# Alignment table of a language-model tower: three blocks instead of five, shifted scores, a lag of three rows

## The chip, the cores and the metric

The kernel runs on one core of one Trainium2 chip. The metric is the device time of one execution in microseconds (us); the median of several executions counts. The profiled execution, from which every row below is taken, is one more execution with its own time.

## The reference, cut to what matters

The tower has three layers: a soft Needleman-Wunsch alignment of 32 pairs of token sequences (128 by 128 cells each), attention, and a mixture of experts. Only the first is touched. Its output is the gradient of the alignment's value by the scores, that is, the posterior of each cell, computed from a forward and a backward table.

```python
# V[i,j] = theta[i-1,j-1] + logsumexp(V[i-1,j-1], V[i-1,j]+A, V[i,j-1]+A)
def step(carry, d):
    prev, prev2 = carry
    ...
    diag = jnp.concatenate([neg1, prev2[:-1]])
    up = jnp.concatenate([neg1, prev[:-1]]) + A
    left = prev + A
    v = jax.nn.logsumexp(jnp.stack([diag, up, left]), axis=0)
    new = jnp.where(valid, th + v, NEG)
    return ((new, prev), None)
...
zx = jnp.take(W_embed, x, axis=0) @ W_proj + b_proj
zy = jnp.take(W_embed, y, axis=0) @ W_proj + b_proj
theta = jnp.einsum('bid,bjd->bij', zx, zy)
A = merged @ W_gap + b_gap[0]
aln = jax.vmap(jax.grad(nw_value, argnums=0))(theta, A)
```

## The kernel before, in words

The scores are computed on TensorE, written to DRAM and read back row by row into TH, so that the 128 partitions hold 32 pairs, two directions (forward, backward) and two halves of the 128 columns (H = 64). The right half runs SKEW = 2 rows behind the left one, hence STEPS = 130 rows. After that the engines walk the table row by row.

The logarithm is split in two. A *gauge* M is the table with the maximum in place of the logsumexp; a *linear* table X holds the correction as plain numbers. For each row s:

- VectorE, `best_from_above` (L1366): the larger of diagonal plus n2a (minus twice the gap) and up, into PSUM; n2a is a per-partition pointer operand. `best_of_row` (L1383): the maximum scan along the row, which gives the gauge row M (semaphore s_row).
- GpSimd, `gauge` (L1199): N = M + TH; then `differences` (L1208): the four differences of neighbouring gauge cells, into C3.
- ScalarE, `coefficients` (L959): the exponentials of these differences into PSUM, in two instructions, as the diagonal one needs the bias n2a (L964, 64 elements) and the other two don't (L965, 128 elements).
- VectorE, `weigh` (L1374): the linear row above, multiplied by two of the coefficients; `sum_of_row` (L1395): the scan that gives the linear row.
- ScalarE, `to_right_half` (L979): copies the last cell of the left half's rows to the right half (the edge copy, L977), after the scan of the row. Every six or seven rows `copy_rows` (L967) copies linear rows out of XP into X (L972), from where SP stores them.

The order of each engine is written out by hand. On VectorE, step k runs `best_from_above(k)`, `weigh(k - LAG)`, `best_of_row(k)`, `sum_of_row(k - LAG)`, with LAG = 4 (L1405). On ScalarE, step e runs `to_right_half(e)`, `coefficients(e - 2)`, then a linear copy if one is due (L1001). On GpSimd, the gauge of row s stands ahead of the differences of row s - 1 (L1218). The table is cut into five blocks of 26 rows. At the end of a block the linear rows drain (LAG steps without a scan), four small instructions (L1428 to L1435) move the exponent of the linear row into the gauge, and the next block starts.

SP's queue holds the score stores and loads (five pieces of 26 rows, the first cut at row FIRST = 11), then the stores of finished gauge and linear rows block by block, the last block in pieces (LAST), and at the end the loads of the first four pairs for the posterior. ScalarE issues the last linear stores itself and then computes the logarithm (L1016). The posterior's first product is at L1468.

Of the kernel before, what the change touches and what calls it, by code (L numbers as in the profile page):

```python
# [5 lines left out]
def tower(nc, tok_x, tok_y, we_t, w_proj, b_proj, w_gap, b_gap, iota66, wqk_pl, wv_bd, w_m, w_g, w_up, v_up, w_down,  # L6
# [10 lines left out]
    ROWS = 26  # L17
    BLKS = 5
    STEPS = ROWS * BLKS
    SKEW = 2  # L20
    FIRST = 11
    LAG = 4
    PITCH = ROWS + 2
    RT = BLKS * PITCH
    RING = 3 * ROWS
    NEG = -100000000.0
    X0 = 2.0 ** -60
    LN2 = 0.6931471805599453
    LNX0 = 60.0 * LN2
    EXPONENT, MANTISSA, ONE = 0x7F800000, 0x007FFFFF, 1 << 23  # L30
    X0_BITS = (127 - 60) * ONE

    ctx = ExitStack()
    with ctx:
# [85 lines left out]
        D = al("D", [128, 4 * H + 2 * RT * (H + 1) + PITCH * PAIRS + (STEPS + RING + 4 * ROWS) * H])  # L120
        at, parts = 0, []
        for shape in ((2, 2 * H), (RT, H + 1), (RT, H + 1), (PITCH, PAIRS), (STEPS, H), (RING, H), (ROWS, 4, H)):
# [8 lines left out]
        free = D[:, at - (RING + 4 * ROWS) * H:at]  # L131
# [116 lines left out]
        s_th = [sem(f"s_th{c}") for c in range(BLKS)]  # L248
# [9 lines left out]
        s_diff = sem("s_diff")  # L258
        s_coef = sem("s_coef")
        s_ren = sem("s_ren")  # L260
        s_lst = [sem(f"s_lst{c}") for c in range(BLKS)]
# [8 lines left out]
        s_thw = [sem(f"s_thw{c}") for c in range(BLKS)]  # L270
# [92 lines left out]
        def span(c, h):  # L363

            lo, hi = max(c * ROWS, SKEW * h), min((c + 1) * ROWS, T + SKEW * h)
            return lo, hi
# [7 lines left out]
        def slot_of(i, r):  # L374

            return i * PITCH + r

# [14 lines left out]
        def edge_rows(e):  # L392

            of_m = e + 1 if e + 1 < ROWS else None
            of_x = e - LAG if 1 <= e - LAG < ROWS else None
            return of_m, of_x

        m_edge, x_edge, edges = {}, {}, 0
        for i in range(BLKS):
# [3 lines left out]
            for e in range(ROWS + LAG):  # L403
                edges += 1
                of_m, of_x = edge_rows(e)
# [72 lines left out]
        def store_rows(eng, c, first, end, gauge=True, linear=True, last=False):  # L478

            for h in range(2):  # L480
                lo, hi = span(c, h)
                lo, hi = max(lo, c * ROWS + first), min(hi, c * ROWS + end)
                if lo >= hi:
                    continue
                at = slot_of(c, lo - c * ROWS + 1)
# [10 lines left out]
        LAST = (0, 12, 19, ROWS - SKEW, ROWS)  # L496
        PARTS = [(0, 7, 13, 20, ROWS)] * (BLKS - 1) + [LAST]

        def copied(i, rows):

            return 4 * i + sum(a < rows for a in PARTS[i][:-1])
        stored = [128] * (BLKS - 1) + [32 * sum(max(span(BLKS - 1, h)[0], (BLKS - 1) * ROWS + a)
                                                < min(span(BLKS - 1, h)[1], (BLKS - 1) * ROWS + b)
                                                for a, b in zip(LAST, LAST[1:]) for h in range(2))]

        @block.sync
        def _(sp):
# [13 lines left out]
            def load_costs(c, first):  # L521
                for h in range(2):
                    lo, hi = span(c, h)
                    lo = max(lo, c * ROWS + first)
# [9 lines left out]
            store_costs(FIRST, ROWS, s_thw[0])  # L534
            sp.wait_ge(s_thw[0], 32)
            load_costs(0, FIRST)
            for c in range(1, BLKS):
                store_costs(c * ROWS, min((c + 1) * ROWS, T), s_thw[c])
# [3 lines left out]
            for c in range(BLKS - 1):  # L542
                sp.wait_ge(s_gauge, ROWS * (c + 1))
                sp.wait_ge(s_copied, copied(c, ROWS))
                store_rows(sp, c, 0, ROWS)
            def gauge_rows(first, end):

                sp.wait_ge(s_gauge, STEPS - ROWS + end)
                store_rows(sp, BLKS - 1, first, end, linear=False, last=True)

            def linear_rows(first, end):

                sp.wait_ge(s_copied, copied(BLKS - 1, end))
                store_rows(sp, BLKS - 1, first, end, gauge=False)

            DONE = (BLKS - 1) * ROWS - SKEW
# [8 lines left out]
            sp.wait_ge(s_lst[BLKS - 2], stored[BLKS - 2])  # L565
# [7 lines left out]
            for c in range(BLKS - 1):  # L573
                sp.wait_ge(s_lst[c], stored[c])
            sp.wait_ge(s_glst, stored[BLKS - 1])
            for d, gauge in ((0, h0q[0]), (1, gb[0])):
                sp.dma_start(*rows_of_first(gauge, g_dram, d, False)).then_inc(s_ldq[0], 16)
            sp.wait_ge(s_lst[BLKS - 1], stored[BLKS - 1])
# [344 lines left out]
        def _(act):  # L923
# [16 lines left out]
            for h in range(2):  # L940
                lo, hi = span(0, h)
# [17 lines left out]
            def coefficients(i, k):  # L959

                s = i * ROWS + k
# [5 lines left out]
            def copy_rows(i, end):  # L967

                first = max(a for a in PARTS[i] if a < end)
                act.wait_ge(s_lin, i * ROWS + end)  # L970
                at = slot_of(i, first + 1)
                nc.scalar.activation(X[:, at:at + end - first, 1:H + 1], XP[:, first + 1:end + 1, 3::2],  # L972
# [6 lines left out]
            def to_right_half(i, e):  # L979

                of_m, of_x = edge_rows(e)
                if of_m is not None:
                    act.wait_ge(s_row, i * ROWS + of_m)
                    m, m_to = M[0:64, slot_of(i, of_m), H:H + 1], M[64:128, slot_of(i, of_m + SKEW), 0:1]
                if of_x is not None:
                    act.wait_ge(s_lin, i * ROWS + of_x)
# [8 lines left out]
            for i in range(BLKS):  # L995
# [5 lines left out]
                for e in range(ROWS + LAG):  # L1001
                    to_right_half(i, e)
                    if 0 <= e - 2 < ROWS:
                        coefficients(i, e - 2)
                    if i > 0 and e == 3:
                        copy_rows(i - 1, ROWS)
                    if e - LAG in PARTS[i][1:-1]:
                        copy_rows(i, e - LAG)
                    if i == BLKS - 1 and e - LAG == LAST[3]:
                        act.wait_ge(s_copied, copied(i, LAST[3]))  # L1010
                        store_rows(act, i, LAST[2], LAST[3], gauge=False)
            copy_rows(BLKS - 1, ROWS)
            act.wait_ge(s_copied, copied(BLKS - 1, ROWS))
            store_rows(act, BLKS - 1, LAST[3], LAST[4], gauge=False)
            act.wait_ge(s_zm, 2)
            nc.scalar.activation(lz[64:96, :], xz[64:96, :], ACT.Ln, scale=2.0 ** 60).then_inc(s_zl, 1)  # L1016
# [158 lines left out]
        def _(pool):  # L1175
# [23 lines left out]
            def gauge(s):  # L1199

                i, k = s // ROWS, s % ROWS
                pool.wait_ge(s_row, s + 1)
                if k == 0 and i > 2:
                    pool.wait_ge(s_lst[i - 3], stored[i - 3])
                pool.tensor_tensor(N[:, s % RING, :], cells(M, slot_of(i, k + 1), 1, H + 1), TH[:, s, :],  # L1205
                                   ALU.add).then_inc(s_gauge, 1)

            def differences(s):  # L1208

                i, k = s // ROWS, s % ROWS  # L1210
                m, n = M[:, slot_of(i, k), 0:H], N[:, s % RING, :]
                pool.wait_ge(s_gauge, s + 1)
                pool.tensor_tensor(C3[:, k, :, :].rearrange("p (r d) c -> p r d c", d=2),  # L1213
# [4 lines left out]
            for i in range(BLKS):  # L1218
                gauge(i * ROWS)
                for s in range(i * ROWS + 1, i * ROWS + ROWS):  # L1220
                    gauge(s)
                    differences(s - 1)
                differences(i * ROWS + ROWS - 1)
            for c in range(BLKS):
                pool.wait_ge(s_lst[c], stored[c])
            pool.wait_ge(s_glst, stored[BLKS - 1])
# [85 lines left out]
        def _(dve):  # L1312
# [52 lines left out]
            for i in range(BLKS):  # L1365
                def best_from_above(k):  # L1366
                    at = slot_of(i, k)
                    need(dve, s_row, i * ROWS + k)
# [493 lines left out]
```

## Time and profile before

| what | us |
|---|---|
| median of 3 runs | 622.25 (619.83 to 622.65) |
| span of the profiled execution | 642.8 |
| busy in it: PE, VectorE, ScalarE, GpSimd | 373.1, 448.4, 394.3, 303.5 |
| row scans L1392 and L1402, 130 each, busy | 44.2, 59.4 |
| differences L1213, 130, busy | 95.0 |

The engines are called PE (TensorE), DVE (VectorE), ACT (ScalarE), POOL (GpSimd) and SP (SyncE, which here only issues DMAs). An entry of the timeline gives the start in us from the span's start, the duration in us, the engine, the line, the operation, what it writes and reads with shapes, and in brackets the idle time of the engine before it and what ended it. All buffers of the alignment are parts of one tile, D; what lies in PSUM is called ps. The table's first scan is at 30.74 and its last at 176.48; attention and experts follow.

### The profile page before, as it was taken

To read this page: it belongs to the slowest core of one execution; us is meant where nothing else is said; L and a number is where in the kernel's file an instruction comes from. 1 tells how busy PE (TensorE), PEld (TensorE's weight loads), DVE (VectorE), ACT (ScalarE), POOL (GpSimd) and SP (SyncE) were. 2 spreads that over 40 slices of the span, in tenths; PEclk is the share of its full clock that TensorE was granted. 3 is DMA by queue.
4 is the path that set the end of the run, shared out by engine and by line. 5 is a ranking of instruction groups with operands and counts; after the bars stand their busy time and mean duration, and the time that the engine had idled before them with its cause. 6 is when DMAs were issued, how large, how long until landed. Compare 5 with 4: busy or idle time off the path is not lost.

```text
span 642.8 us, 14076 instructions
## 1 busy us (share of the span) xinstructions
PE 373.1 (58%) x3595; PEld 326.1 (51%) x3595; DVE 448.4 (70%) x1539; ACT 394.3 (61%) x1176; POOL 303.5 (47%) x478
## 2 busy tenths in 40 slices
PE   3300000000004787877797767998888789999990
PEld 2200000000002565665566557887887789988990
DVE  4499999999957679899977745667656234343662
ACT  3266666665724888898888925556544446555650
POOL 1097979797923112132365440343454545444331
PEclk9999999999999988888888879899999989999996
DMA  5279855141664333352010010111222221214544
GB/s 113 48 143 179 150 109 106 21 87 35 150 153 130 101 116 116 113 150 73 18 35 27 30 47 14 34 48 43 52 59 64 72 58 56 59 53 117 150 131 114
DMA packets 113292, 54.26 MB, mean 84 GB/s; under 512 B 57102, under 2 KB 108942, under 8 KB 113061
## 3 DMA queue, kind: packets, MB, share of 16 engines
q1 hardware_dynamic: 103758, 43.49, 29.0%
q0 software_dynamic: 4320, 8.47, 4.0%
q10 hardware_dynamic: 5136, 1.41, 1.0%
q8 instruction: 31, 0.51, 0.3%
q14 instruction: 47, 0.38, 0.2%
HBM read 29.61 MB, written 24.19 MB: 84 GB/s over the span
## 4 chain that ended last, share of the span: by engine, by line
PE 34%; DVE 27%; issue 12%; ACT 10%; POOL 5%; DMA 5%; another core or an unknown queue 2%; SPq 1%; ACTq 1%; DVEq 1%; POOLq 0%
PE ps L859 18%; PE ps L869 7%; DVE D L1392 5%; POOL D L1213 3%; ACT sq L1071 3%; DVE D L1380 3%; DVE D L1402 2%; DVE ps L1371 2%; PE ps L781 2%; DMA D<-in_tok_x 2%; DVE mn L1525 2%; POOL D L1205 1%; PE ps L791 1%; PE ps L787 1%
## 5 line engine op out<-in xcount | busy, mean ns | idle before, releaser
L859 PE MATMUL ps<-xcol,wspace 128*128 128x128 f32 x1136 | 144.1, 281 | 20.5 <-ACT xcol L1103 15.9
L859 PEld LDWEIGHTS ps<-xcol,wspace 128*128 128x128 f32 x1136 | 134.7, 194 | 25.0 <-ACT xcol L1103 19.0
L1732 DVE TENSOR_TENSOR sq<-sq,ps 128x512 f32<-128x512 f32 x71 | 48.8, 687 | 86.9 <-PE ps L859 43.5
L1253 POOL DMA_INDIRECT xd_dram<-pay,slot x64 | 62.5, 977 | 94.2 <-ACT sq L1109 66.6
L1292 POOL DMA_INDIRECT y_dram<-ybuf,dest x71 | 69.9, 984 | 74.3 <-ACT ybuf L1117 49.5
L1213 POOL TENSOR_TENSOR D<-D 128x256 f32<-128x256 f32 x130 | 95.0, 733 | 0.0
L731 PE MATMUL ps<-zdiag,ones_f 32*128 32x32 f32 x2 | 0.6, 405 | 160.9 <-DVE zdiag L1448 160.9
L731 PEld LDWEIGHTS ps<-zdiag,ones_f 32*128 32x128 f32 x2 | 0.5, 304 | 161.2 <-DVE zdiag L1448 161.2
L1071 ACT ACTIVATE sq<-sq,mn 128x128 f32<-128x128 f32 x256 | 78.0, 393 | 0.0
L869 PE MATMUL ps<-wdn,sq 128*128 x568 | 77.0, 280 | 1.7 <-ACT ybuf L1117 1.6
L1109 ACT ACTIVATE sq<-ps 128x512 f32<-128x512 f32 x71 | 42.3, 596 | 52.6 <-PE ps L859 52.5
L869 PEld LDWEIGHTS ps<-wdn,sq 128*128 128x128 f32 x568 | 70.2, 195 | 2.5 <-issue 2.3
L977 ACT ACTIVATE D<-D 64x2 f32<-64x2 f32 (+1 forms) x154 | 31.1, 202 | 53.4 <-DVE D L1392 42.3
L1205 POOL TENSOR_TENSOR D<-D 128x64 f32<-128x64 f32 x130 | 39.9, 307 | 47.1 <-DVE D L1392 46.3
L781 PE MATMUL ps<-eye_sb,sq 128*128 128x128 f32 x256 | 42.9, 322 | 32.5 <-DVE pt L1531 19.2
L1402 DVE TENSOR_TENSOR_SCAN D<-ps,D 128x128 f32<-128x128 f32 x130 | 59.4, 457 | 1.1 <-DVE D L1380 0.3
L781 PEld LDWEIGHTS ps<-eye_sb,sq 128*128 128x128 f32 x256 | 34.6, 166 | 45.9 <-issue 37.3
L1117 ACT ACTIVATE ybuf<-ps,rowgate 128x128 f32<-128x128 f32 x71 | 26.0, 366 | 41.8 <-PE ps L869 33.4
L1392 DVE TENSOR_TENSOR_SCAN D<-ps,D 128x64 f32<-128x64 f32 x130 | 44.2, 340 | 8.4 <-DMA D<-th_dram 7.7
L1525 DVE TENSOR_REDUCE mn<-sq 128x8 f32<-128x1024 f32 x32 | 38.8, 1212 | 13.9 <-ACT sq L1064 11.1
L1126 ACT ACTIVATE wspace<-wspace 128x512 f32 x71 | 44.7, 630 | 3.7 <-PE ps L859 0.7
L1749 DVE COPY wspace<-wspace 128x512 f32 x71 | 31.1, 438 | 20.6 <-issue 9.2
(223 smaller groups left out, 816.1 us busy)
## 6 DMA issues: line engine op xcount, KB each, us to landing
stage<-xd_dram SPq DMA_DIRECT2D x71, 65.0 KB
D<-th_dram SPq DMA_DIRECT2D x14, 208.0 KB, 5.0
g_dram<-D SPq DMA_DIRECT2D x14, 208.0 KB, 4.6
x_dram<-D SPq DMA_DIRECT2D x14, 208.0 KB, 4.7
wspace<-in_w_up SPq DMA_DIRECT2D x8, 256.0 KB, 3.9
wspace<-in_v_up SPq DMA_DIRECT2D x8, 256.0 KB, 4.8
wdn<-in_w_down SPq DMA_DIRECT2D x8, 256.0 KB, 5.1
out<-thf SPq DMA_DIRECT2D x8, 256.0 KB
```

Of the source, the lines that this page charges most:

```text
L781: last = nc.tensor.transpose(ps[:, 5 + h // 4, T * (h % 4):T * (h % 4) + T], sq[n % 3][:, T * h:T * h + T], eye_sb[:])
L859: m = nc.tensor.matmul(ps[:, 3 + half, T * n:T * n + T], w[:, T * n:T * n + T], xcol[c % 2], start=True, stop=True)
L869: m = nc.tensor.matmul(ps[:, 7, 0:E], hid[c % 2][:, T * n:T * n + T], wdn[:, bass.ds(e, 1), n, :].rearrange("p e n -> p (e n)"), start=(n ...
L1071: m = nc.scalar.activation(v, v, ACT.Exp, bias=mn[:, n % 3, h:h + 1], scale=-1.0)
L1205: pool.tensor_tensor(N[:, s % RING, :], cells(M, slot_of(i, k + 1), 1, H + 1), TH[:, s, :], ALU.add).then_inc(s_gauge, 1)
L1213: pool.tensor_tensor(C3[:, k, :, :].rearrange("p (r d) c -> p r d c", d=2), bass.AP(tensor=m.tensor, offset=m.offset, ap=[m.ap[0], [H + 1, ...
L1253: pool.indirect_dma_start(xd_dram, bass.IndirectOffsetOnAxis(slot[:, q, j, k:k + 1], 0), pay[q % 3][:, k, j, :], None).then_inc(s_sc[2 * k ...
L1292: pool.indirect_dma_start(y_dram, bass.IndirectOffsetOnAxis(dest[:, w:w + 1], 0), yrow[w], None, bounds_check=2 * NB * T - 1, oob_is_err=F ...
L1392: nc.vector.tensor_tensor_scan(row(M, at), above(k), TH[:, s, :], cells(M, at, 0, 1), ALU.max, ALU.subtract).then_inc(s_row, 1)
L1402: nc.vector.tensor_tensor_scan(XP[:, k + 1, 2:PAIRS], weights_of(s)[:, 2, :], U[:, k % 2, :], linear(k + 1, 0), ALU.mult, ALU.add).then_in ...
L1525: V_.tensor_reduce(mn[:, n % 3, :], sq[n % 3][:].rearrange("p (h s) -> p h s", s=T), AX.X, ALU.min).then_inc(s_mn, 1)
L1732: V_.tensor_tensor(hid[c % 2], act_up[c % 2], ps[:, 4, :], ALU.mult).then_inc(s_hid, 1)
```

## The change

1. Blocks of 43, 44 and 43 rows (BLOCKS) in place of five of 26. Scores are still loaded in five pieces (COSTS); rows are stored in six groups (GROUPS: 26, 17, 22, 22, 17, 26). The buffer of differences holds 16 rows, that of N 65 rows instead of 78, and the exponent offset of the linear table is 50 instead of 60.
2. LAG is 3 instead of 4.
3. Shifted scores: n2a is added to TH itself, once per row, by new ScalarE instructions of up to four rows (`shift_costs`). Then the diagonal needs no term of its own: `best_from_above` becomes a plain maximum without the pointer operand, and the three exponentials of a row become one instruction of 192 elements.
4. At the start of a block, GpSimd computes the first row's differences ahead of the second row's gauge.

```diff
-    ROWS = 26
-    BLKS = 5
...
+    GROUPS = (0, 26, 43, 65, 87, 104, 130)
...
+    COSTS = (0, 26, 52, 78, 104, 130)
...
+    BLOCKS = (0, 43, 87, 130)
...
-    LAG = 4
...
+    LAG = 3
...
-                nc.scalar.activation(w[:, 0, ::2], C3[:, k, 0, :], ACT.Exp, bias=n2a[:, 0:1]).then_inc(s_coef, 1)
-                nc.scalar.activation(w[:, 1:3, ::2], C3[:, k, 1:3, :], ACT.Exp).then_inc(s_coef, 1)
...
+                nc.scalar.activation(w[:, :, ::2], C3[:, s % CR, 0:3, :], ACT.Exp).then_inc(s_coef, 1)
+
+            def shift_costs(first):
+
+                k = SHIFTS.index(first)
+                if first == 0:
+                    act.wait_ge(s_first, 64)
+                if first == FIRST or first in COSTS[1:-1]:
+                    act.wait_ge(s_th[0 if first == FIRST else COSTS.index(first)], 64)
+                rows = TH[:, first:SHIFTS[k + 1], :]
+                nc.scalar.activation(rows, rows, ACT.Identity, bias=n2a[:, 0:1]).then_inc(s_shift, 1)
+
+            for first in SHIFTS[:-1]:
+                if first < AHEAD:
+                    shift_costs(first)
...
+        AHEAD = 4
+        bounds = (0, 2, FIRST) + COSTS[1:]
+        SHIFTS = [at for lo, hi in zip(bounds, bounds[1:]) for at in range(lo, hi, 4)] + [STEPS]
...
+        CUTS = (0, 7, 13, 20, 26, 32, 38, 43, 51, 58, 65, 73, 80, 87, 93, 99, 104, 116, 123, 128, 130)
...
-                for e in range(ROWS + LAG):
+                for e in range(rows_of(i) + LAG):
                     to_right_half(i, e)
-                    if 0 <= e - 2 < ROWS:
+                    if e < rows_of(i) and BLOCKS[i] + e + AHEAD in SHIFTS[:-1]:
+                        shift_costs(BLOCKS[i] + e + AHEAD)
+                    if 0 <= e - 2 < rows_of(i):
                         coefficients(i, e - 2)
...
+                if s in GROUPS:
+                    for c in range(NG):
+                        if s >= RING and s < GROUPS[c + 1] + RING and GROUPS[c] + RING < GROUPS[GROUPS.index(s) + 1]:
+                            pool.wait_ge(s_lst[c], stored[c])
...
-                gauge(i * ROWS)
-                for s in range(i * ROWS + 1, i * ROWS + ROWS):
+                gauge(BLOCKS[i])
+                differences(BLOCKS[i])
+                gauge(BLOCKS[i] + 1)
+                for s in range(BLOCKS[i] + 2, BLOCKS[i + 1]):
                     gauge(s)
                     differences(s - 1)
...
-                    nc.vector.scalar_tensor_tensor(above(k), cells(M, at, 0, H), n2a[:, 0:1], row(M, at),
-                                                   ALU.add, ALU.max).then_inc(s_above, 1)
+                    nc.vector.tensor_tensor(above(k), cells(M, at, 0, H), row(M, at), ALU.max).then_inc(s_above, 1)
...
-                    if s == 0:
-                        dve.wait_ge(s_first, 64)
-                    if s == FIRST or (k == 0 and i > 0):
-                        dve.wait_ge(s_th[i], 64)
+                    if s in SHIFTS:
+                        dve.wait_ge(s_shift, SHIFTS.index(s) + 1)
...
-                link(V_.scalar_tensor_tensor(xf[:], xf[:], 1.0 / X0, xb[:, :, ::-1], ALU.mult, ALU.mult))
+                link(V_.tensor_tensor(xf[:], xf[:], xb[:, :, ::-1], ALU.mult))
```

## Rows read from the trace of the kernel before

**Rows 1.** Busy time by stretch (us, instructions): the table's rows alone.

```profile
30.70:176.50 145.80, 0.00 (x0) 0.00 (x0) 142.31 (x526) 93.67 (x421) 125.83 (x257) 1.00 0.56 108
```

**Rows 2.** Timeline of one plain row and the start of the next two.

```profile
45.22 0.34 DVE L1392 TENSOR_TENSOR_SCAN D<-ps,D 128x64 f32<-128x64 f32 x1
45.48 0.46 DVE L1402 TENSOR_TENSOR_SCAN D<-ps,D 128x128 f32<-128x128 f32 x1
45.60 0.20 ACT L977 ACTIVATE D<-D 64x2 f32<-64x2 f32 x1 [0.39 <-DVE D L1392]
...
45.71 0.30 ACT L964 ACTIVATE ps<-D,n2a 128x64 f32<-128x64 f32 x1
45.85 0.27 DVE L1371 SCALAR_TENSOR_TENSOR ps<-D,n2a 128x64 f32<-128x64 f32 x1
45.91 0.72 POOL L1213 TENSOR_TENSOR D<-D 128x256 f32<-128x256 f32 x1
45.95 0.26 ACT L965 ACTIVATE ps<-D 128x128 f32<-128x128 f32 x1
46.03 0.28 DVE L1380 TENSOR_TENSOR D<-D,ps 128x128 f32<-128x128 f32 x1
46.23 0.34 DVE L1392 TENSOR_TENSOR_SCAN D<-ps,D 128x64 f32<-128x64 f32 x1
...
47.05 0.28 DVE L1380 TENSOR_TENSOR D<-D,ps 128x128 f32<-128x128 f32 x1
```

**Rows 3.** Timeline of VectorE at the boundary of blocks one and two.

```profile
55.33 0.34 DVE L1392 TENSOR_TENSOR_SCAN D<-ps,D 128x64 f32<-128x64 f32 x1
...
58.09 0.48 DVE L1402 TENSOR_TENSOR_SCAN D<-ps,D 128x128 f32<-128x128 f32 x1
...
58.93 0.48 DVE L1402 TENSOR_TENSOR_SCAN D<-ps,D 128x128 f32<-128x128 f32 x1
...
60.57 0.35 DVE L1392 TENSOR_TENSOR_SCAN D<-ps,D 128x64 f32<-128x64 f32 x1
...
62.99 0.35 DVE L1392 TENSOR_TENSOR_SCAN D<-ps,D 128x64 f32<-128x64 f32 x1
```

**Rows 4.** ScalarE's groups by line and shape: busy us, mean ns, idle before.

```profile
L1071 ACT ACTIVATE sq<-sq,mn 128x128 f32<-128x128 f32 x256 | 78.0, 393 | 0.0
...
L972 ACT ACTIVATE D<-D 128x448 f32<-128x448 f32 x9 | 5.5, 614 | 0.2
...
L972 ACT ACTIVATE D<-D 128x384 f32<-128x384 f32 x8 | 4.4, 555 | 0.2
```

**Rows 5.** Timeline: the table's ends and what lies around them.

```profile
30.74 0.35 DVE L1392 TENSOR_TENSOR_SCAN D<-ps,D 128x64 f32<-128x64 f32 x1 [7.69 <-DMA D<-th_dram]
...
35.83 1.88 SPq L527 DMA_DIRECT2D D<-th_dram  x4
...
176.48 0.34 DVE L1392 TENSOR_TENSOR_SCAN D<-ps,D 128x64 f32<-128x64 f32 x1
...
183.15 0.20 ACT L1016 ACTIVATE lz<-xz 32x1 f32<-32x1 f32 x1 [0.92 <-ACT D L972]
183.46 0.24 DVE L1448 SCALAR_TENSOR_TENSOR zdiag<-lz,mz,eye_sb 32x32 f32<-32x32 f32 x1 [2.12 <-ACT lz L1016]
...
188.38 0.68 DVE L1468 SCALAR_TENSOR_TENSOR xf<-xf,xb 128x512 f32<-128x512 f32 x1
```

**Rows 6.** Timeline of ScalarE where a linear copy meets the edge copy.

```profile
42.19 0.61 ACT L972 ACTIVATE D<-D 128x448 f32<-128x448 f32 x1
...
42.82 0.21 ACT L977 ACTIVATE D<-D 64x2 f32<-64x2 f32 x1
```

**Rows 7.** DMA issues by line: KB each, median us from issue to landing.

```profile
D<-th_dram SPq DMA_DIRECT2D x4, 120.0 KB, 3.3
```

**Rows 8.** Timeline where the maximum from above and the differences start together.

```profile
76.87 0.79 DVE L1371 SCALAR_TENSOR_TENSOR ps<-D,n2a 128x64 f32<-128x64 f32 x1
76.87 0.70 POOL L1213 TENSOR_TENSOR D<-D 128x256 f32<-128x256 f32 x1
```

More of the change, by code:

```diff
@@ L247, in tower @@
         s_thr = sem("s_thr")
-        s_th = [sem(f"s_th{c}") for c in range(BLKS)]
+        s_th = [sem(f"s_th{c}") for c in range(NC)]
         s_gap = sem("s_gap")
@@ L258, in tower @@
         s_diff = sem("s_diff")
+        s_shift = sem("s_shift")
         s_coef = sem("s_coef")
         s_ren = sem("s_ren")
-        s_lst = [sem(f"s_lst{c}") for c in range(BLKS)]
+        s_lst = [sem(f"s_lst{c}") for c in range(NG)]
         s_glst = sem("s_glst")
@@ L269, in tower @@
         s_tokx = [sem(f"s_tokx{k}") for k in range(2)]
-        s_thw = [sem(f"s_thw{c}") for c in range(BLKS)]
+        s_thw = [sem(f"s_thw{c}") for c in range(NC)]
         s_qkh = sem("s_qkh")
@@ L361, in cells, with span @@
             return t[:, s, lo:hi]
-        def span(c, h):
-            lo, hi = max(c * ROWS, SKEW * h), min((c + 1) * ROWS, T + SKEW * h)
+        def span(c, h, groups=GROUPS):
+            lo, hi = max(groups[c], SKEW * h), min(groups[c + 1], T + SKEW * h)
             return lo, hi
@@ L376, in slot_of, with slot_after, rows_of @@
             return i * PITCH + r
+        def slot_after(s):
+            i = max(i for i in range(BLKS) if BLOCKS[i] <= s)
+            return slot_of(i, s - BLOCKS[i] + 1)
+        def rows_of(i):
+            return BLOCKS[i + 1] - BLOCKS[i]
         def above(k):
@@ L495, in tower, with copied @@
         CHUNKS = 2 * NX
[L496 to L504, printed above, removed]
+        LAST = (0, 12, 19, STEPS - GROUPS[-2] - SKEW, STEPS - GROUPS[-2])
+        CUTS = (0, 7, 13, 20, 26, 32, 38, 43, 51, 58, 65, 73, 80, 87, 93, 99, 104, 116, 123, 128, 130)
+        def copied(end):
+            return CUTS.index(end)
+        stored = [128] * (NG - 1) + [32 * sum(max(span(NG - 1, h)[0], GROUPS[-2] + a)
+                                              < min(span(NG - 1, h)[1], GROUPS[-2] + b)
+                                              for a, b in zip(LAST, LAST[1:]) for h in range(2))]
+        AHEAD = 4
+        bounds = (0, 2, FIRST) + COSTS[1:]
+        SHIFTS = [at for lo, hi in zip(bounds, bounds[1:]) for at in range(lo, hi, 4)] + [STEPS]
         @block.sync
@@ L522, in load_costs @@
                 for h in range(2):
-                    lo, hi = span(c, h)
-                    lo = max(lo, c * ROWS + first)
+                    lo, hi = span(c, h, COSTS)
+                    lo = max(lo, COSTS[c] + first)
                     for d in range(2):
@@ L564, in _ @@
             linear_rows(LAST[0], LAST[1])
-            sp.wait_ge(s_lst[BLKS - 2], stored[BLKS - 2])
+            for c in range(NG - 1):
+                sp.wait_ge(s_lst[c], stored[c])
             for d, gauge, linear in ((0, h0q[0], xf), (1, gb[0], xb)):
@@ L1218, in _ @@
             for i in range(BLKS):
-                gauge(i * ROWS)
-                for s in range(i * ROWS + 1, i * ROWS + ROWS):
+                gauge(BLOCKS[i])
+                differences(BLOCKS[i])
+                gauge(BLOCKS[i] + 1)
+                for s in range(BLOCKS[i] + 2, BLOCKS[i + 1]):
                     gauge(s)
                     differences(s - 1)
-                differences(i * ROWS + ROWS - 1)
-            for c in range(BLKS):
+                differences(BLOCKS[i + 1] - 1)
+            for c in range(NG):
                 pool.wait_ge(s_lst[c], stored[c])
-            pool.wait_ge(s_glst, stored[BLKS - 1])
+            pool.wait_ge(s_glst, stored[NG - 1])
             pool.memset(msk[:, 4, :], 0.0)
```

163 lines of the change are left out of this document (83 added, 80 removed).

## The prediction

> **What bounds the kernel now.** The page's slices show a first quarter without PE, and every line of the diff but one lies there: the alignment table. So I read the busy times of that stretch first [rows 1]: PE has none, VectorE is busy 142.31 of 145.80 us, GpSimd 125.83, ScalarE 93.67. Then the timeline of one plain row [rows 2], which is what the argument rests on. VectorE runs four instructions a row without a gap: the row's maximum scan (L1392, 45.22), the sum scan (L1402, 45.48), the next row's `above` (L1371, 45.85), `weigh` (L1380, 46.03), and the next maximum scan at 46.23: 1.01 us a row. Beside them the row goes a longer way: scan end 45.56, ScalarE's edge copy 45.60, GpSimd's gauge and differences (45.91), ScalarE's two exponentials. The second of these ends at 46.21 and its `weigh` starts at 47.05, so ScalarE has 0.84 us to spare. That slack is what LAG = 4 buys, and the reader is to see that it is less than one row.
>
> **The change part by part.**
>
> *Three blocks, not five.* A boundary costs 5.24 us from the last maximum scan of a block (55.33) to the first of the next (60.57) [rows 3]: four drained sums 0.84 apart (58.09, 58.93), four small instructions, `above`, scan. With LAG 3 one drained row goes, and the last two exponentials, which now come one row nearer to their differences, give back some 0.2: 4.6 us each, two of them. Then a block's start, first to fourth scan, took 2.42 (60.57 to 62.99). I take 2.55: the differences now go ahead of the second gauge row, which brings the first coefficients earlier, but the first `weigh` now stands before the fourth scan and waits for coefficients that follow the third scan by the loop below.
>
> *The plain row.* `coefficients(k)` is queued on ScalarE behind the edge copy of row k + 2, which waits for scan k + 2. With LAG 4, `weigh(k)` stands two scans later; with LAG 3 it stands ahead of the very next one, and that scan waits behind it. So scan, edge copy, coefficients, `weigh`, scan become one loop within one row. From [rows 2]: scan start to edge 0.38, edge to coefficients 0.11, the exponential, 0.03 from its end to a VectorE instruction that waits for it (scan end 45.56 to edge 45.60 is the same hop), `weigh` to scan 0.20. The merged exponential has 192 elements: 0.26 for 128 and 64 more at 0.92 ns (448 against 384 elements in [rows 4]) give 0.31. Sum 1.03 (1.025 before rounding), against 1.01 now. Without the merge it would be 1.22, so the merge is what makes LAG 3 possible, and no more. The bounds are 1.01 (no hop) and 1.10 (a hop of 0.10, as from 183.35, the end of L1016, to 183.46, the VectorE instruction after it) [rows 5]. A cheaper `above` (no pointer operand) then buys nothing: VectorE waits at `weigh` instead.
>
> Structure in sum: before, scan 0 starts at 30.74 and scan 129 at 176.48, 145.74 us [rows 5]. After: three starts 7.65, two boundaries 9.2, and 118 rows (39 + 40 + 39) at 1.025, 120.95: 137.8. That is 7.9 us gained.
>
> *Shifted scores.* 36 new ScalarE instructions add the gap to four score rows each (128 x 256, in place, with a pointer operand); two run at the start, 34 stand in the row loop, **between the edge copy and the coefficients**, so inside the loop just described. No row shows this shape. The nearest is L1071, 128 x 128 in place with a pointer operand: 0.393, and 0.305 a piece where they run back to back (78.0 us for 256) [rows 4]; 128 more elements at 0.92 ns give 0.51, or 0.42 overlapped. A copy that writes SBUF was not overlapped by its neighbours: L972 starts at 42.19 and the edge copy after it at 42.82, 0.63 for a duration of 0.61 [rows 6]. Held like that, the shift begins 0.22 after the edge copy's start and not 0.11, and the coefficients follow some 0.43 later (next to a PSUM write there is overlap, 45.71 to 45.95 for 0.30): 0.54 more in such a row. From below it is 0.42 (overlap on both sides), from above 0.62 (none). I take 0.54, since the copy is the nearer in kind. What has 0.84 us of cover today has none: there is nothing in that row that could hide it, as VectorE has only this row's `weigh` next and GpSimd waits for the scan. Two of the 34 (in the last row of blocks one and two) precede differences that are late anyway and are free. The others: 26 of four rows, 14.0; four of two rows at 0.43, 1.7; one of three and one of one row, 0.9: **16.6 us** (13 to 19).
>
> *Smaller terms.* At the start the first shift stands between the landing and scan 0: 0.4. Row 11's scores are needed by the shift in row 7 and no longer by scan 11: their loads are issued from 35.83 to 37.71, each takes 3.3 to land [rows 5, 7], so the last lands at about 40.6, while ScalarE reaches that shift at about 39.3: 1.5 (0 to 2). ScalarE's linear copies now touch the next edge copy: seven rows (0.61) run past it by 0.05, eight by 0.1, twelve by 0.35: 0.9 together. The stores go out in six groups instead of five, eight more issues on SP, which is behind the table except at its end; there the last group of 17 rows is stored ahead of the final one instead of 26, and the table is later, so SP's queue is no longer what the first loads wait for. Before, 11.90 us lie between scan 129 and the first product (188.38) [rows 5]; I take 1.2 off, to ScalarE's last stores and the logarithm (183.15), which keep their place (0 to 2). GpSimd's waits for stored rows come 39 rows or more after those rows were computed, 39 us of plain rows: nothing. The product at L1468 has two tensor inputs with or without the constant: nothing.
>
> Sum: -7.9 + 16.6 + 0.4 + 1.5 + 0.9 - 1.2 = **+10.3 us**. In the profiled execution that is 642.8 to 653.1. The runs' median is 622.25, 20.6 below the span; nothing shown tells where these lie, and the alignment waits on semaphores and fixed instruction times, so I carry the difference over unscaled: **632.5**. The bounds of its own terms (shifts -4 to +3, row -2 to +9, the rest -2 to +2) give 625 to 645.
>
> **The rivals.**
>
> *The shifts are covered (not slower).* If the coefficients of a shift row were not what `weigh` waits for, the 16.6 and the 0.9 fall away: -7.9 + 0.4 + 1.5 - 1.2, so 615; with the shorter `above` setting the pace at some 0.95 a row, 606. It decides where a shift costs under 0.24 us (7.9 over 32). For it speaks the 0.84 us that cover such work today; against it, that one row fewer takes 1.01 away and the merge gives back 0.19. **0.11.**
>
> *It cancels.* Shifts at the low end, plain rows at 1.01 and the tail's 2 us: within 3 us of 622. **0.10.**
>
> *`above` loses GpSimd's port.* At 76.87 `above` and the differences start together; `above` takes 0.79 instead of 0.27, 0.52 longer; in plain rows it starts 0.06 ahead (45.85, 45.91) and loses nothing [rows 2, 8]. Two of 130 rows went this way. If the new form, issued at another moment, lost in every row, 118 x 0.52 would be 61 us on top: 693. The Trainium skill, SBUF — State Buffer, section Who interferes with whom, says that a VectorE instruction with two SBUF inputs contends with a GpSimd instruction that reads SBUF, and that the second to issue blocks until the first is done; the trace agrees (0.79, ending 0.09 after the differences). By that rule alone the old `above` and the new one are alike. The scan, which sets both starts, is not moved against them, and without a pointer operand `above` asks no later. **0.04.**
>
> *Slower as forecast*: **0.75**, with 632.5.
>
> **How the numbers follow.** About 0.5%, 3.1 us, is what a measurement of this kernel can tell from no change. Faster by more: the covered shifts, 0.11. Within: 0.11 (the cancelling case and a sliver of the lower end). Slower: 0.78. The range takes in the bounds of the forecast, 625 to 645, and reaches to 623; it leaves out the covered and the port case and half of the cancelling one.
>
> **What would show it.** Plain rows at 1.03 and rows with a shift at 1.5 to 1.6, in a pattern of every fourth; `weigh` released by ScalarE's coefficients; the shift starting 0.2 after an edge copy and taking 0.5; two boundaries of 4.6 us; VectorE's busy share in the table falling below nine tenths. I am wrong if shift rows are as long as plain ones, if plain rows drop below 1.0, or if `above` shows 0.7 and more in many rows.

## The result, and the profile after

| | before | after |
|---|---|---|
| median us (lowest to highest of 4 runs each) | 621.04 (619.77 to 622.65) | 641.11 (638.96 to 643.02) |
| ratio, 95% interval | | 1.033 [1.0294, 1.0367] |
| first scan of the table, us | 30.74 | 31.09 |
| first to last scan of the table, us | 145.74 | 167.45 |
| last scan to the posterior's first product, us | 11.90 | 10.14 |

The change makes the kernel 20.1 us slower by the medians. Spans can't be compared here: the profiled execution of before took 24 us longer than that of after behind the first product, where the change touches only the posterior's products (642.8 - 188.38 = 454.4, against 639.2 - 208.68 = 430.5). Up to the first product the two traces agree with the medians: it starts at 208.68 instead of 188.38, 20.3 us later.

The same stretch by busy times, the table's rows of the changed kernel (window, its length, then PE, PEld, DVE, ACT, POOL, granted clock, DMA share, GB/s), answers to [rows 1]:

```profile
31.05:198.60 167.55, 0.00 (x0) 0.00 (x0) 140.30 (x520) 83.77 (x318) 122.31 (x257) 1.00 0.50 98
```

VectorE's work shrank by 2 us and its share fell from 98% to 84%: the engine that set the pace is now idle for 27 us of the stretch, where it was idle for 3.5. What ended the longer waits of that stretch stands here (engine, line waited for: us in total, times, longest):

```profile
ACT D L1011 <- DVE D L1428: 76.1, 111, 1.1
...
DVE D L1418 <- ACT ps L985: 20.1, 35, 0.9
DVE D L1428 <- ACT D L995: 8.1, 1, 8.1
...
ACT D L995 <- DMA D<-th_dram: 0.3, 1, 0.3
```

VectorE's `weigh` (now L1418) waits for ScalarE's coefficients (L985), and ScalarE's edge copy (L1011) for VectorE's maximum scan (L1428): two engines that wait for each other in turn, in every row. (The 8.1 us ahead of L1428 is the start of the table. In a plain row VectorE is idle for only 0.06 us ahead of `weigh`, 47.29 to 47.35 below, which is too short for this list: its 35 are the rows with a shift and a few others.) The timeline shows one row with a shift and one without, as [rows 2] did for before; the engine, line, operation and shapes stand behind start and duration:

```profile
44.80 0.34 DVE L1428 TENSOR_TENSOR_SCAN D<-ps,D 128x64 f32<-128x64 f32 x1
45.06 0.46 DVE L1440 TENSOR_TENSOR_SCAN D<-ps,D 128x128 f32<-128x128 f32 x1
45.18 0.20 ACT L1011 ACTIVATE D<-D 64x2 f32<-64x2 f32 x1
...
45.41 0.51 ACT L995 ACTIVATE D<-D,n2a 128x256 f32<-128x256 f32 x1
45.44 0.21 DVE L1410 TENSOR_TENSOR ps<-D 128x64 f32<-128x64 f32 x1
...
45.83 0.31 ACT L985 ACTIVATE ps<-D 128x192 f32<-128x192 f32 x1
46.24 0.29 DVE L1418 TENSOR_TENSOR D<-D,ps 128x128 f32<-128x128 f32 x1 [0.60 <-ACT ps L985]
...
46.45 0.34 DVE L1428 TENSOR_TENSOR_SCAN D<-ps,D 128x64 f32<-128x64 f32 x1
46.71 0.46 DVE L1440 TENSOR_TENSOR_SCAN D<-ps,D 128x128 f32<-128x128 f32 x1
46.82 0.20 ACT L1011 ACTIVATE D<-D 64x2 f32<-64x2 f32 x1 [0.69 <-DVE D L1428]
...
46.94 0.31 ACT L985 ACTIVATE ps<-D 128x192 f32<-128x192 f32 x1
47.08 0.21 DVE L1410 TENSOR_TENSOR ps<-D 128x64 f32<-128x64 f32 x1
47.12 0.71 POOL L1250 TENSOR_TENSOR D<-D 128x256 f32<-128x256 f32 x1
47.35 0.29 DVE L1418 TENSOR_TENSOR D<-D,ps 128x128 f32<-128x128 f32 x1
47.55 0.34 DVE L1428 TENSOR_TENSOR_SCAN D<-ps,D 128x64 f32<-128x64 f32 x1
```

Follow the plain row, from the scan at 46.45 to the next at 47.55: edge copy 0.38 later, coefficients 0.11 after that, 0.31 for them, then 0.10 until `weigh`, 0.20 to the scan. That is 1.11 us. The row before it has the shift (45.41, 0.51) between edge copy and coefficients and takes 1.65. The median plain row is 1.107; 32 rows hold a shift, and 25 of them take 1.64 or more.

The sum of the prediction, put beside what this trace gives for the same terms:

| term (us) | predicted | measured |
|---|---|---|
| three starts, first to fourth scan | 7.65 | 8.77 (3.25, 2.74, 2.77) |
| two boundaries | 9.2 | 9.55 (4.95, 4.60) |
| 118 plain rows | 120.95 (1.025 each) | 130.6 (1.107 each) |
| what shifts, the FIRST load and copies add to rows | 16.6 + 1.5 + 0.9 = 19.0 | 18.5 |
| **first to last scan** | 156.8 | 167.45 |
| first scan later by | 0.4 | 0.35 |
| behind the last scan | -1.2 | -1.76 |
| **against before** | +10.3 | +20.3 |

The shifts cost what they were said to cost: 16.0 us in 31 of the 118 rows, and 0.54 in the third row of the first block, which the table counts with the starts. 9.7 of the 10.0 us that the forecast lacks lie in one term, the plain row.

That the fourth line of the table agrees so well is in part luck. Besides 16.0 us of shifts it holds 0.33 for the load instead of 1.5, 0.35 for the copies instead of 0.9, and 1.8 us that were not in the sum: rows 24 and 114, which hold no shift and take 1.57 and 1.56, and rows 5, 59 and 95 with 0.9 together.

### The profile page after: what moved, and what is told of

Same layout as the page of the kernel before. It is cut to its first block, busy times and chain, and to the rows that moved or that the text cites. A ratio compares the mean times of both kernels' runs of the same rounds, so it can differ in the third digit from the quotient of the medians.

```text
span 639.2 us, 13980 instructions
## 1 busy us (share of the span) xinstructions
PE 363.0 (57%) x3595; PEld 320.0 (50%) x3595; DVE 448.8 (70%) x1531; ACT 386.3 (60%) x1069; POOL 299.4 (47%) x478
## 3 DMA queue, kind: packets, MB, share of 16 engines
q10 hardware_dynamic: 5136, 1.41, 1.1%
## 4 chain that ended last, share of the span: by engine, by line
PE 32%; DVE 31%; issue 13%; ACT 11%; DMA 6%; POOL 3%; DVEq 1%; SPq 1%; ACTq 1%; POOLq 0%
PE ps L880 16%; PE ps L890 8%; DVE D L1428 7%; DVE D L1440 5%; ACT sq L1108 2%; DVE ps L1410 2%; ACT ps L985 2%; DMA D<-in_tok_x 2%; PE ps L802 2%; DVE mn L1563 2%; DVE D L1418 2%; DVE st L1512 1%; PE ps L779 1%; ACT D L1011 1%; POOL xd_dram L1292 1%
## 5 line engine op out<-in xcount | busy, mean ns | idle before, releaser
L880 PE MATMUL ps<-xcol,wspace 128*128 128x128 f32 x1136 | 142.6, 278 | 7.8 <-DVE sq L1770 4.8
L1250 POOL TENSOR_TENSOR D<-D 128x256 f32<-128x256 f32 x130 | 89.4, 689 | 0.2
L1011 ACT ACTIVATE D<-D 64x2 f32<-64x2 f32 (+1 forms) x141 | 28.8, 204 | 83.3 <-DVE D L1428 76.1
L1418 DVE TENSOR_TENSOR D<-D,ps 128x128 f32<-128x128 f32 x130 | 37.6, 289 | 25.7 <-ACT ps L985 20.3
L1428 DVE TENSOR_TENSOR_SCAN D<-ps,D 128x64 f32<-128x64 f32 x130 | 44.8, 345 | 9.0 <-ACT D L995 8.1
```

The lines of the kernel that those rows point to most:

```text
L880: m = nc.tensor.matmul(ps[:, 3 + half, T * n:T * n + T], w[:, T * n:T * n + T], xcol[c % 2], start=True, stop=True)
L1250: pool.tensor_tensor(C3[:, s % CR, :, :].rearrange("p (r d) c -> p r d c", d=2), bass.AP(tensor=m.tensor, offset=m.offset, ap=[m.ap[0], [H ...
L1418: nc.vector.tensor_tensor(twos(u[:, 0:1], u[:, 1:2]), linear_row(k), weights_of(BLOCKS[i] + k)[:, 0:2, ::2], ALU.mult).then_inc(s_weigh, 1)
L1428: nc.vector.tensor_tensor_scan(row(M, at), above(k), TH[:, s, :], cells(M, at, 0, 1), ALU.max, ALU.subtract).then_inc(s_row, 1)
```

## Experiments

Each time is a median beside runs of the kernel before on the same chip; "table" is the time from the first to the last scan in the run's profile. Lines are those of the changed kernel unless a kernel's own are given.

### The shift behind the coefficients

ScalarE's order within a step, nothing else:

```diff
-                    if e < rows_of(i) and BLOCKS[i] + e + AHEAD in SHIFTS[:-1]:
-                        shift_costs(BLOCKS[i] + e + AHEAD)
                     if 0 <= e - 2 < rows_of(i):
                         coefficients(i, e - 2)
+                    if e < rows_of(i) and BLOCKS[i] + e + AHEAD in SHIFTS[:-1]:
+                        shift_costs(BLOCKS[i] + e + AHEAD)
```

> The changed kernel with one thing moved: a shift stands behind the row's coefficients on ScalarE instead of ahead of them. Theory (place): a shift costs 0.53 us because it stands inside the one-row loop scan, edge copy, coefficients, weigh, scan; behind the coefficients it falls into ScalarE's idle time, shift rows become plain rows of 1.11 us, 32 x 0.53 = 17 us go: about 624 us. Rival (work): a shift row is longer because ScalarE has that much more to do, or because the shift writes the score rows beside the scans, wherever it stands: about 641 us.

Measured: 625.07 us, ratio 1.0094 [1.0062, 1.0126]; table 152.50. The timeline of this kernel, a row with a shift:

```profile
44.41 0.31 ACT L985 ACTIVATE ps<-D 128x192 f32<-128x192 f32 x1
...
44.75 0.51 ACT L995 ACTIVATE D<-D,n2a 128x256 f32<-128x256 f32 x1
44.83 0.29 DVE L1418 TENSOR_TENSOR D<-D,ps 128x128 f32<-128x128 f32 x1
45.03 0.34 DVE L1428 TENSOR_TENSOR_SCAN D<-ps,D 128x64 f32<-128x64 f32 x1
45.30 0.46 DVE L1440 TENSOR_TENSOR_SCAN D<-ps,D 128x128 f32<-128x128 f32 x1
45.41 0.20 ACT L1011 ACTIVATE D<-D 64x2 f32<-64x2 f32 x1 [0.15 <-DVE D L1428]
```

`weigh` no longer waits for the shift (44.83, 0.10 after the coefficients' end), and the shift is over at 45.26, before the scan at 45.03 lets the edge copy go. Row 45.03 to 46.14 is 1.11 like the other plain ones. The table is 15 us shorter and the median 16 us lower: that much of the 20 hangs on the **place** of the shift, not on its 0.5 us of work, as the same 36 instructions are still there. The first block's start falls from 3.25 to 2.71 and its boundary from 4.95 to 4.57, as each of them held a shift.

### The order of `weigh`'s two waits

```diff
-                    need(dve, s_lin, BLOCKS[i] + k)
                     dve.wait_ge(s_coef, BLOCKS[i] + k + 1)
+                    need(dve, s_lin, BLOCKS[i] + k)
```

> The changed kernel with one thing swapped: weigh waits for the coefficients first and for the linear row second, instead of the other way round. Theory (order of waits): the 0.10 us from the end of the coefficients to weigh is 0.03 of signal and 0.07 of an extra wait instruction on VectorE's sequencer, which holds the wait that ends last; swapped, the hop is 0.03, plain rows are 1.04 instead of 1.11, 118 x 0.07 = 8 us go: about 633 us. Rival (latency): 0.10 is what ScalarE's results in PSUM need to reach VectorE; rows stay at 1.11 and the time at 641 us.

Measured: 634.26 us, ratio 1.021 [1.0173, 1.0247]; table 159.97. A plain row of this kernel:

```profile
46.72 0.31 ACT L985 ACTIVATE ps<-D 128x192 f32<-128x192 f32 x1
...
47.07 0.29 DVE L1418 TENSOR_TENSOR D<-D,ps 128x128 f32<-128x128 f32 x1
47.27 0.34 DVE L1428 TENSOR_TENSOR_SCAN D<-ps,D 128x64 f32<-128x64 f32 x1
...
48.31 0.34 DVE L1428 TENSOR_TENSOR_SCAN D<-ps,D 128x64 f32<-128x64 f32 x1
```

From the coefficients' end (47.034) `weigh` now starts 0.033 us later, not 0.102, the row is 1.04, and the table 7.5 us shorter. The records of VectorE's queue say why. In the changed kernel the wait written last, for the coefficients (L1414), is an instruction of its own, and `weigh` carries only the other; swapped, it carries the coefficients' (start, end, instruction):

```
changed:  46.935  47.247  ACT  coefficients L985, signals s_coef
          47.283  47.304  DVE  EVENT_SEMAPHORE L1414, waits for s_coef
          47.349  47.637  DVE  weigh L1418, waits for s_lin
swapped:  46.722  47.034  ACT  coefficients L985, signals s_coef
          46.992  47.013  DVE  EVENT_SEMAPHORE, waits for s_lin
          47.067  47.356  DVE  weigh L1418, waits for s_coef
```

The Trainium skill, Perfetto Trace Analysis, section Identifying Dependency Chains, says that an instruction that waits for several engines may get EventSemaphore instructions ahead of it that hold the further conditions; the trace agrees. The price here is 0.07 us when that one ends last.

### Both

The two edits together.

> Both edits together: shifts behind the coefficients, and the waits of weigh swapped. Place and order of waits: plain rows of 1.04 us throughout, about 616 us, 5 us below the kernel before. Work and order of waits: 633. Place and latency: 624. Neither: 641.

Measured: 619.02 us, ratio 0.9986 [0.9968, 1.0005]; table 145.53, rows 1.04. The repairs nearly add up (15.0 and 7.5 us of table alone, 21.9 together), and the change comes out level with the kernel before. The last 3 us that were expected lie in single rows. The row that waits for the scores from row 11 on takes 2.51 instead of 1.04, because ScalarE now gets there earlier (the shift's wait for the DMA is 1.55 us, 0.35 in the changed kernel). Rows 47, 69 and 91, where a linear copy follows a shift on ScalarE and holds up the next edge copy, take 1.26, 1.48 and 1.49. Row 78 takes 1.58, as its `above` takes 0.71; in the changed kernel the shift of that row covered this. Other rows with a linear copy cost 0.05 to 0.11.

### Four rows behind again, with both edits

```diff
-    LAG = 3
+    LAG = 4
```

> Both edits, and LAG 4 again. Theory (place, one-row loop): with a row of slack ScalarE is out of the loop, and VectorE sets the pace alone; with the cheaper maximum (0.21 us instead of 0.26) rows take about 0.97 us, against one more drained row of 0.84 at each of two boundaries and one more start row in each of three blocks: about 611 us, faster than with LAG 3. Rival: GpSimd, busy for almost all of a row before, sets the pace at 1.0 or more, or the lag of three rows was worth more than the loop costs: 616 us or more.

Measured: 616.15 us, ratio 0.9931 [0.9908, 0.9954]; table 142.54, rows 1.03 and not 0.97. The expectation fell, and in an instructive way:

```profile
46.03 0.46 DVE L1440 TENSOR_TENSOR_SCAN D<-ps,D 128x128 f32<-128x128 f32 x1
...
46.40 0.21 DVE L1410 TENSOR_TENSOR ps<-D 128x64 f32<-128x64 f32 x1
...
46.59 0.29 DVE L1418 TENSOR_TENSOR D<-D,ps 128x128 f32<-128x128 f32 x1
```

With LAG 4 the coefficients are there long before; what `weigh` waits for last is the linear row, that is, the sum scan which ends at 46.49. In this order of waits that one stands alone, and `weigh` starts 0.10 after it. The swap that gains 7 us at LAG 3 costs 9 here: the wait that ends last belongs on the instruction, and which one that is depends on the lag.

### Four rows behind alone

The changed kernel with LAG = 4, nothing else.

> The changed kernel with LAG 4 and nothing else: the shifts stay ahead of the coefficients and the waits of weigh as they are. Theory (the lag exposed the shifts): with one row of slack the coefficients of a shift row, 0.53 us late, are still in time, no row is longer for its shift, and VectorE sets the pace at about 0.97 us: about 610 us. If the shifts' place mattered at any lag: 16 us more, 626. Rival (pace): rows of 1.03 as in the run with LAG 4 before, about 616.

Measured: 609.53 us, ratio 0.984 [0.9788, 0.9892]; table 134.03. The median row is 0.96: with a lag of four the shifts have cover, even ahead of the coefficients. Only row 122 is much longer (1.56), where the linear copy of 12 rows follows a shift on ScalarE. Against the change that is 31.6 us by the medians, and 33.4 of table, for one number. `weigh` lost its wait for coefficients but for one row (2.4 us, the load of row 11's scores: that row takes 3.48), and boundaries cost 5.19 instead of 4.6 to 4.95, the drained row that LAG 3 saves.

### Four rows behind, shifts behind the coefficients, and two rows ahead

The first kernel has LAG = 4 and the first edit above; the second shifts scores two rows before their use instead of four, as well.

```diff
-        AHEAD = 4
+        AHEAD = 2
```

> LAG 4 with the shifts behind the coefficients and the waits of weigh in the old order. Theory (the wait on its own costs 0.07 us, and the one to put on its own is the one that ends early): with LAG 4 weigh is held by the linear row, not by the coefficients; the swap gave the slow hop to the linear row (sum's end to weigh 0.10) and made the row 1.03; in the old order weigh starts 0.03 after the sum or behind the maximum's own 0.13 or so, and the row is 0.97 to 0.98: 117 x 0.055 = 6 us below the 616.2 measured with the swap, about 610. Rival: the 0.18 from the maximum to weigh is what VectorE needs to take the next instruction, whatever waits stand there, or GpSimd's 0.98 sets the pace: rows of 1.03 and 616.

> The run before with the shifts issued two rows ahead of their use instead of four. Row 9 took 2 us longer in the runs with LAG 4, since the shift of the rows from 11 on stands there and their loads land only at about 40.8 us; two rows later they have landed. Theory: 1.5 to 2 us below the run before, about 608, and no row late for its scores, as a shift ends 0.7 us before the scan that needs it. Rival: shifts now come late and rows in every fourth place grow by 0.1 or more: 612.

Measured: 607.19 us, ratio 0.9796 [0.9744, 0.9848], table 133.71; and 605.53 us, ratio 0.9758 [0.971, 0.9806], table 131.19. AHEAD = 2 takes the stall of the first load away (a row of 3.12 becomes one of 1.25), 2.5 us of table. The second kernel is the fastest of all, 15.3 us below the kernel before and 35.6 below the change. Its rows:

```profile
44.67 0.46 DVE L1440 TENSOR_TENSOR_SCAN D<-ps,D 128x128 f32<-128x128 f32 x1
...
45.04 0.21 DVE L1410 TENSOR_TENSOR ps<-D 128x64 f32<-128x64 f32 x1
...
45.16 0.29 DVE L1418 TENSOR_TENSOR D<-D,ps 128x128 f32<-128x128 f32 x1
45.37 0.34 DVE L1428 TENSOR_TENSOR_SCAN D<-ps,D 128x64 f32<-128x64 f32 x1
45.63 0.46 DVE L1440 TENSOR_TENSOR_SCAN D<-ps,D 128x128 f32<-128x128 f32 x1
45.75 0.21 ACT L1011 ACTIVATE D<-D 64x2 f32<-64x2 f32 x1 [0.52 <-DVE D L1428]
```

VectorE runs without a gap again, as in [rows 2], but at 0.95 to 0.96 a row: `above` takes 0.21 and not 0.27.

### Three blocks alone

From the changed kernel: unshifted scores, the two exponentials, `above` with its pointer operand, LAG = 4.

```diff
-                nc.scalar.activation(w[:, :, ::2], C3[:, s % CR, 0:3, :], ACT.Exp).then_inc(s_coef, 1)
+                nc.scalar.activation(w[:, 0, ::2], C3[:, s % CR, 0, :], ACT.Exp, bias=n2a[:, 0:1])
+                nc.scalar.activation(w[:, 1:3, ::2], C3[:, s % CR, 1:3, :], ACT.Exp).then_inc(s_coef, 1)
...
-                    nc.vector.tensor_tensor(above(k), cells(M, at, 0, H), row(M, at), ALU.max).then_inc(s_above, 1)
+                    nc.vector.scalar_tensor_tensor(above(k), cells(M, at, 0, H), n2a[:, 0:1], row(M, at),
+                                                   ALU.add, ALU.max).then_inc(s_above, 1)
```

> Three blocks alone, on the changed kernel: scores not shifted, two exponentials with the bias, the maximum with its pointer operand, LAG 4. Theory: a boundary and a block's start cost 5.24 and 4.38 us for six rows in the kernel before, against 6 x 1.01 for six plain rows, so each of the two boundaries removed is worth 3.6: 7 us, about 613 us, with rows of 1.01. Rival: the longer blocks bring a new wait (buffers, stored rows), and the gain is below 3 us: 617 or more.

Measured: 611.63 us, ratio 0.9846 [0.9793, 0.99]; table 137.03, rows 1.01. Three blocks in place of five are worth 8.7 us of table. Some 7 of them are the two boundaries and starts, as expected; 1.1 come from two rows of before (1.56 and 1.57, the first is that of [rows 8]) in which `above` met the differences and which have no like here. What the shifted scores bring at LAG 4 is the difference to the kernel with LAG 4 alone: rows of 0.96 instead of 1.01. `above` shows it, in VectorE's groups of this kernel and of the fastest one (line, shapes, count, busy us, mean ns, idle before):

```profile
L1395 DVE SCALAR_TENSOR_TENSOR ps<-D,n2a 128x64 f32<-128x64 f32 x129 | 35.8, 278 | 0.6
```

```profile
L1410 DVE TENSOR_TENSOR ps<-D 128x64 f32<-128x64 f32 x129 | 29.0, 225 | 0.6
```

### A block's first differences behind the second gauge row again

```diff
-                differences(BLOCKS[i])
-                gauge(BLOCKS[i] + 1)
-                for s in range(BLOCKS[i] + 2, BLOCKS[i + 1]):
+                for s in range(BLOCKS[i] + 1, BLOCKS[i + 1]):
```

> The changed kernel with one part undone: at a block's start GpSimd runs the second row's gauge ahead of the first row's differences again. Theory: ScalarE's first coefficients are queued behind the third row's edge copy, which waits for the third scan, so earlier differences reach nobody earlier; a start (first to fourth scan, 3.25, 2.73 and 2.77 us in the changed kernel) stays within 0.2 us, or shortens by some 0.3 where the earlier differences delayed the maximum from above (0.60 instead of 0.23 at 32.13). The time stays within 2 us of 641. Rival, the prediction's words: the differences ahead of the second gauge bring the first coefficients earlier. Then each start grows by the gauge's 0.3 us or more, and the time by some 1 us.

Measured: 641.97 us, ratio 1.0346 [1.0299, 1.0393]; table 167.23. The starts take 2.88, 2.72 and 2.74 instead of 3.25, 2.74 and 2.77: nothing is lost, and in the first block 0.37 is gained. So this part of the change brings nothing; the first coefficients are queued behind the third row's edge copy. In the changed kernel's first block it even costs something, as GpSimd and VectorE show there:

```profile
31.94 0.70 POOL L1250 TENSOR_TENSOR D<-D 128x256 f32<-128x256 f32 x1
32.60 0.29 POOL L1243 TENSOR_TENSOR D<-D 128x64 f32<-128x64 f32 x1
```

```profile
31.48 0.23 DVE L1410 TENSOR_TENSOR ps<-D 128x64 f32<-128x64 f32 x1
...
32.13 0.60 DVE L1410 TENSOR_TENSOR ps<-D 128x64 f32<-128x64 f32 x1
```

The second `above` (32.13) starts while the differences run (31.94 to 32.64) and takes 0.60, until just after their end; the first took 0.23. The other two blocks lose 0.35 in the same place (a gap of 1.00 from second to third scan, 0.65 without this part) and get it back in the next gap (1.09, against 1.41). The first block does not, as its next gap holds a shift (1.58, against 1.57).

### LAG 3 without the shifted scores

The diff of "three blocks alone", with LAG = 3 kept.

> The changed kernel with unshifted scores, that is three blocks and LAG 3 with the two exponentials and the maximum with the pointer operand: no shift in any row, no merge. Theory, one loop of scan, edge copy, coefficients, weigh within a row: the two exponentials take 0.50 from the first's start to the second's end where the merged one takes 0.31, so a plain row is 1.11 + 0.19 = 1.30, no row longer for a shift, and the table some 118 x 1.30 + 9.9 for two boundaries + 8 for three starts = 171 us; the time 643 to 647, about that of the change itself. Rival: only part of the exponentials lies in the loop, VectorE's four instructions still set the pace; rows 1.01 to 1.11, table 140 to 150, time 615 to 625.

Measured: 645.13 us, ratio 1.038 [1.0336, 1.0424]; table 172.89, rows 1.29. One plain row of this kernel:

```profile
44.84 0.20 ACT L998 ACTIVATE D<-D 64x2 f32<-64x2 f32 x1
...
44.95 0.30 ACT L985 ACTIVATE ps<-D,n2a 128x64 f32<-128x64 f32 x1
...
45.19 0.26 ACT L986 ACTIVATE ps<-D 128x128 f32<-128x128 f32 x1
45.55 0.29 DVE L1404 TENSOR_TENSOR D<-D,ps 128x128 f32<-128x128 f32 x1 [0.18 <-ACT ps L986]
45.76 0.34 DVE L1416 TENSOR_TENSOR_SCAN D<-ps,D 128x64 f32<-128x64 f32 x1
```

The whole chain of exponentials lies in the loop: 0.11 + 0.50 + 0.10 from edge copy to `weigh`. With this run the two main parts of the change stand in a square, all with three blocks:

| us | LAG 4 | LAG 3 |
|---|---|---|
| plain scores, two exponentials | 611.6 | 645.1 |
| shifted scores, one exponential | 609.5 | 641.1 |

By these medians the lag costs 32 us in one row and 34 in the other; shifting gains 2 and 4 us, with intervals that overlap, and 3.0 and 5.4 us of table. At LAG 3 it gains because the merge (0.18 in each of 118 rows, 22 us) is worth a little more than the shifts cost there.

## Why the prediction was right or wrong

**The side and the loop: right.** The forecast said that LAG 3 closes scan, edge copy, coefficients and `weigh` into a loop within one row, and that the shifts lie in it. The loop is read directly from the timeline of after; LAG 4 alone opens it (rows 0.96, 609.53 us), and moving the shift off it takes 15 us off the table. VectorE's busy share fell below nine tenths, and `weigh` is released by L985, as the section on what would show it asked.

**The shifts: right, in size too, but for one that was to be free.** Predicted: begin 0.22 after the edge copy's start, 0.51 long, coefficients 0.43 later, 0.54 in all for four rows and 0.43 for two. Measured: 0.23, 0.51, 0.42, 0.53 to 0.54 and 0.42 to 0.43. The copy that [rows 6] showed was the right neighbour. Of the two that were to be free, that in the last row of the second block was (it lies beside a row of 1.11, and the boundary takes 4.60 with it and 4.60 with the shift behind the coefficients). That in the first block was not: a linear copy stands ahead of it, so it starts only at 84.35 and holds the coefficients until 84.77, and the boundary takes 4.95, against 4.57 with the shift behind them.

```profile
83.54 0.56 ACT L1006 ACTIVATE D<-D 128x384 f32<-128x384 f32 x1
...
84.35 0.51 ACT L995 ACTIVATE D<-D,n2a 128x256 f32<-128x256 f32 x1
84.77 0.31 ACT L985 ACTIVATE ps<-D 128x192 f32<-128x192 f32 x1
```

**The plain row: wrong in one term, and it is most of the miss.** The step that failed is "0.03 from its end to a VectorE instruction that waits for it (scan end 45.56 to edge 45.60 is the same hop)". It measured 0.10, the end that the prediction kept as its upper bound. The row is 0.08 longer than the forecast's, 9.7 us in 118 rows; 0.07 of that is this hop, and 0.01 is spread over the other links. It is not the same hop. The edge copy's wait for the scan is carried by the edge copy; `weigh` has two waits, and the one for the coefficients stands alone ahead of it. The row of the upper bound, L1448 at 183.46 [rows 5], was the one to take: its records hold an instruction that only waits as well (L1446, 183.39 to 183.41), for the logarithm it follows. "Nearest" should have meant the same arrangement of waits, not a hop between other engines with the smaller number. The swap of the waits shows that this is the cause: 1.11 becomes 1.04, and 6.9 us of the time go, 7.5 of the table.

**Smaller terms.** A start was put at 2.55; without its shift (0.54) the first takes 2.71, the others 2.74 and 2.77. The reason given for a gain there, first differences ahead, is wrong, as undoing it showed: what the earlier differences win in the third gap, the slowed `above` loses in the second. The third gap is a row of the loop (1.09 and 1.10 in blocks two and three), so a part of the remaining 0.2, about 0.05, is the hop again (1.04 with the waits swapped). Boundaries at 4.6: 4.60, and 4.95 with the shift named above. The stall for row 11's scores was put at 1.5; the row with it takes 1.97 instead of 1.64, 0.33. Its mechanism was right, its size depends on when ScalarE arrives: here at 40.1, as the rows were slower than thought, against a landing at 40.45:

```profile
39.89 0.21 ACT L1011 ACTIVATE D<-D 64x2 f32<-64x2 f32 x1 [0.69 <-DVE D L1428]
...
40.45 0.51 ACT L995 ACTIVATE D<-D,n2a 128x256 f32<-128x256 f32 x1 [0.35 <-DMA D<-th_dram]
40.86 0.31 ACT L985 ACTIVATE ps<-D 128x192 f32<-128x192 f32 x1
```

In the faster versions that keep AHEAD = 4 the same load costs 1.5 to 2.5 us (both edits, and LAG 4). The 12-row linear copy added 0.28 (0.35 predicted). Behind the table -1.76 came instead of -1.2, within the 0 to 2 given.

**The rivals.** Covered shifts: not at LAG 3, but the price named for that case, 606 with the shorter `above` at some 0.95 a row, is what LAG 4 reaches (rows 0.96, 605.5 to 609.5). The condition for it was the lag, not the length of a shift. "Without the merge it would be 1.22" was low by the same hop, 1.29. The loss of GpSimd's port did not come in every row: `above` takes 0.21, but 0.57 to 0.70 in six places, the second row of each block and three others. Two of these, rows 24 and 114, are longer for it by 0.47 and 0.45, terms that the sum did not have. Row 24, in which `above` starts 0.08 into the differences:

```profile
61.97 0.70 POOL L1250 TENSOR_TENSOR D<-D 128x256 f32<-128x256 f32 x1
62.05 0.70 DVE L1410 TENSOR_TENSOR ps<-D 128x64 f32<-128x64 f32 x1
```

**That the time fell inside the range** is owed to the bound, not to the value taken: with its 1.10 for the plain row the same sum gives +19.2, and 641.4.

**Left open.** Rows 5, 59 and 95 take 1.36 to 1.47 with no wait that the trace names, and the same rows are long in the other kernels with LAG 3. They add about 1 us; their cause stays open. So does what brings `above` and the differences together in rows 24, 78 and 114.

## What to carry to other kernels

A lag of software pipelining is slack that several engines share: before shortening it, list every instruction that would then lie between a step's input and its output on all engines, its waits included, and check that the sum is below the step's pace; an edit that adds work to the same stretch must be summed with it. Where an instruction waits for two things, let the one that ends last be the one written first, if the trace shows the other as a wait of its own, and look again after each change of schedule. And work that must be added to an in-order queue goes behind the instruction that others wait for.

## What the runs showed of the hardware that was not expected

- Of two waits of a VectorE instruction the one written last stood alone on the queue for `weigh` and for both scans in all of these kernels. If that one ends last, the instruction starts 0.10 us after the producer's end; if the carried one does, 0.03. It was seen with ScalarE as producer (0.102 and 0.033) and with VectorE itself (0.10 and 0.03, LAG 4 with and without the swap).
- A maximum of 128x64 without a pointer operand took 0.207 us where the form with one took 0.27 in plain rows; in the means, 225 against 278 ns.
- An order of GpSimd's instructions that reaches nobody earlier can still slow VectorE: 0.60 us for an `above` of 0.23 that started 0.19 into the differences. The Trainium skill, SBUF — State Buffer, section Who interferes with whom, says that an instruction of VectorE with two SBUF inputs and a GpSimd instruction that reads SBUF contend, and that the order of issue decides who blocks; these two rows agree.
